# A split-precision MLP tower on eight cores: the first layer's later chunks in halves, and one bank for two output pieces

## The diff under test

In the first layer, chunks 4 to 7 are loaded and split in halves of 512 columns, as chunks 1 to 3 were, and x is loaded and split block by block (eight pieces for six). In the last layer, the second row block's columns 512 to 1024, which were two pieces of 256 columns in banks of their own all the way, are now one matmul of 512 columns in bank 3 for chunks 0 to 17. For chunks 18 to 23 they are two pieces of 256 columns in banks 4 and 5, which start from zero. A new VectorE step, add_base, adds bank 3 and the output bias into SBUF, and the two pieces add this in place of the bias.

```diff
-Z_PIECES = ((0, 0, 512, 0), (0, 512, 1024, 1), (1, 0, 512, 2), (1, 512, 768, 3), (1, 768, 1024, 4))
+Z_PIECES = ((0, 0, 512, 0), (0, 512, 1024, 1), (1, 0, 512, 2), (1, 512, 768, 4), (1, 768, 1024, 5))
+WHOLE = (1, 512, 1024, 3)
+Z_MAIN = Z_PIECES[:3] + (WHOLE,)
...
-X_PIECES = ((0, 1), (1, 2), (2, 3), (3, 4), (4, 6), (6, 8))
-HALVED = 4
-LEAD = (((0, 0, 256), (0, 256, 512), (0, 512, D))
-        + tuple((c, lo, lo + 512) for c in range(1, HALVED) for lo in (0, 512))
-        + tuple((c, 0, D) for c in range(HALVED, K)))
+X_PIECES = tuple((k, k + 1) for k in range(K))
+LEAD = ((0, 0, 256), (0, 256, 512), (0, 512, D)) + tuple((c, lo, lo + 512) for c in range(1, K) for lo in (0, 512))
...
+        base = x_prod[:, 0:N // R, :].rearrange("p a r -> p (a r)")
...
                 for p in pieces:
-                    nc.tensor.matmul(z_out(p), hi, w_hi_part[:, p[1]:p[2]], start=q == 0, stop=False)
+                    nc.tensor.matmul(z_out(p), hi, w_hi_part[:, p[1]:p[2]], start=q == first, stop=False)
                     nc.tensor.matmul(z_out(p), hi, w_lo_part[:, p[1]:p[2]], start=False, stop=False)
...
-            wait_bank_read(pe, TILES - BANKS + len(Z_PIECES) - 1)
-            for q in range(3 * K - TAIL):
+            wait_bank_read(pe, TILES - BANKS + max(p[3] for p in Z_PIECES))
+            for q in range(tail):
...
-                    last = z_step(q, [p for _, p in pieces_of(r)])
+                    last = z_step(q, main_pieces(r))
...
-                    last = z_step(q, [piece])
+                    last = z_step(q, [piece], 0 if piece in Z_MAIN else tail)
...
             def add_out_bias(i):
                 piece = Z_PIECES[i]
+                _, lo, hi, _ = piece
+                bias = out_bias[:, lo:hi]
+                if piece not in Z_MAIN:
+                    dve.wait_ge(base_ready, 1)
+                    bias = base[:, lo - WHOLE[1]:hi - WHOLE[1]]
                 dve.wait_ge(z_done, i + 1)
-                nc.vector.tensor_tensor(z_out(piece), z_out(piece), out_bias[:, piece[1]:piece[2]],
-                                        ALU.add).then_inc(z_biased, 1)
+                nc.vector.tensor_tensor(z_out(piece), z_out(piece), bias, ALU.add).then_inc(z_biased, 1)
+
+            def add_base():
+                dve.wait_ge(cross_ready, K)
+                wait_chunk_used(dve, TILES + 3 * K - TAIL - 1)
+                nc.vector.tensor_tensor(base, z_out(WHOLE), out_bias[:, WHOLE[1]:WHOLE[2]],
+                                        ALU.add).then_inc(base_ready, 1)
...
             dve.wait_ge(ln_loaded, 48)
+            add_base()
             for i in (0, 1):
```

More of the change, by code:

```diff
@@ L150, in rec_tower @@
         z_done = sem("z_done")
+        base_ready = sem("base_ready")
         z_biased = sem("z_biased")
@@ L165, in z_out, with main_pieces @@
             return bank[:, b, 0:hi - lo]
-        def pieces_of(r):
-            return [(i, p) for i, p in enumerate(Z_PIECES) if p[0] == r]
+        def main_pieces(r):
+            return [p for p in Z_MAIN if p[0] == r]
         def wait_tile(eng, t):
@@ L352, in _, with z_step @@
                 last.then_inc(chunk_done, 1)
-            def z_step(q, pieces):
+            tail = 3 * K - TAIL
+            def z_step(q, pieces, first=0):
                 act, k, r = dest[NORMED[q // K]], q % K, pieces[0][0]
@@ L360, in z_step @@
                 for p in pieces:
-                    nc.tensor.matmul(z_out(p), hi, w_hi_part[:, p[1]:p[2]], start=q == 0, stop=False)
+                    nc.tensor.matmul(z_out(p), hi, w_hi_part[:, p[1]:p[2]], start=q == first, stop=False)
                     nc.tensor.matmul(z_out(p), hi, w_lo_part[:, p[1]:p[2]], start=False, stop=False)
                 for p in pieces:
-                    last = nc.tensor.matmul(z_out(p), lo, w_hi_part[:, p[1]:p[2]], start=False, stop=q == 3 * K - 1)
-                return last
-            wait_bank_read(pe, TILES - BANKS + len(Z_PIECES) - 1)
-            for q in range(3 * K - TAIL):
+                    last = nc.tensor.matmul(z_out(p), lo, w_hi_part[:, p[1]:p[2]], start=False,
+                                            stop=q == (tail - 1 if p is WHOLE else 3 * K - 1))
+                return last
+            wait_bank_read(pe, TILES - BANKS + max(p[3] for p in Z_PIECES))
+            for q in range(tail):
                 if q % K == 0:
@@ L374, in _ @@
                 for r in range(RT):
-                    last = z_step(q, [p for _, p in pieces_of(r)])
+                    last = z_step(q, main_pieces(r))
                 last.then_inc(chunk_done, 1)
             for i, piece in enumerate(Z_PIECES):
-                for q in range(3 * K - TAIL, 3 * K):
+                for q in range(tail, 3 * K):
                     if i == 0:
                         pe.wait_ge(w_ready, split_count(TILES + q))
-                    last = z_step(q, [piece])
+                    last = z_step(q, [piece], 0 if piece in Z_MAIN else tail)
                 last.then_inc(z_done, 1)
```

## The program it belongs to

```python
# x: 2048 x 1024; all weights 1024 x 1024 but out_w, 3072 x 1024; all float32
linear_out = x @ linear_w + linear_b
deep_out = silu(x @ deep1_w + deep1_b)
deep_out = silu(deep_out @ deep2_w + deep2_b)
cross_term = x * (x @ cross_w.T) + cross_b
cross_out = cross_term @ proj_w + proj_b
combined = concatenate([linear_out, deep_out, cross_out], axis=-1)
combined = (combined - bn_mean) * rsqrt(bn_var + BN_EPS) * bn_gamma + bn_beta
out = silu(combined @ out_w + out_b)
out = (out - mean(out)) * rsqrt(var(out) + LN_EPS) * ln_gamma + ln_beta   # by rows
```

## Baseline

| what | value |
|---|---|
| time, median of 3 runs | 198.6 us (198.05 to 198.74) |
| the profiled execution's own time | 197.6 us |
| span of the profiled core | 195.8 us (eight cores: 194.4 to 195.8) |
| TensorE busy | 186.0 us, 95% of the span |
| VectorE, ScalarE busy | 128.4 us, 110.6 us |
| granted TensorE clock, the profiled core's mean | 0.986 |
| TensorE busy from 31 to 180 us | 149 of 149 us |
| DMA share and rate, 23 to 27 us | 1.02 and 0.95; 353 and 324 GB/s |
| split of a whole first-layer chunk | ScalarE 1.06 us, VectorE 1.23 us |
| split of half a first-layer chunk | ScalarE 0.63 us, VectorE 0.69 us |
| first layer, chunk 4's ScalarE split starts / chunk 7's | 18.68 us / 26.41 us |

### Its profile

One profiled execution on the slowest core, in us unless ns is written; L12 is line 12 of the kernel. 1 busy time (PEld: TensorE's weight loads), 2 busy tenths in 40 slices (PEclk: granted clock), 3 DMA queues, 4 the chain that ended last, 5 costly groups with the idle time before them and its releaser, 6 DMA issues.

```text
span 195.8 us, 2784 instructions; the slowest of 8 cores (194.4 to 195.8 us)
## 1 busy us (share of the span) xinstructions
PE 186.0 (95%) x1028; PEld 161.0 (82%) x1028; DVE 128.4 (66%) x194; ACT 110.6 (57%) x186; POOL 13.1 (7%) x24
## 2 busy tenths in 40 slices
PE   7899999999999999999999999999999999999940
PEld 7688878888888888888888888888888888888940
DVE  1274659679999778789867676943454345433774
ACT  3365559799997766889666766644324432322020
POOL 2480000200000000000000000000000000000311
PEclk9999999999999999999999999999999999999995
DMA  3999998979987845546886556688666650000023
GB/s 40 297 292 300 337 325 282 269 182 324 289 208 226 278 147 196 197 136 223 276 229 200 175 189 206 212 241 228 186 202 202 172 173 0 0 3 0 0 107 107
DMA packets 13533, 37.47 MB, mean 191 GB/s; under 512 B 1344, under 2 KB 5056, under 8 KB 13520
## 3 DMA queue, kind: packets, MB, share of 16 engines
q1 hardware_dynamic: 13056, 35.66, 58.8%
q0 software_dynamic: 464, 1.64, 3.1%
HBM read 36.25 MB, written 1.05 MB: 190 GB/s over the span
## 4 chain that ended last, share of the span: by engine, by line
PE 77%; DMA 10%; DVE 4%; SPq 2%; ACT 2%; issue 1%; POOL 1%; POOLq 1%; DVEq 0%; ACTq 0%
PE bank L287 32%; PE bank L292 16%; DMA w_raw<-stream 10%; PE bank L361 10%; PE bank L362 10%; PE bank L364 10%; DVE stats L579 1%; SPq L271 1%; DVE bank L572 1%; ACT w_split L395 1%; SPq L252 1%; DVE w_split L495 1%; POOLq L85 1%; POOL rstd L655 1%; ACT y L482 1%
## 5 line engine op out<-in xcount | busy, mean ns | idle before, releaser
L503 DVE TENSOR_TENSOR w_split<-w_raw,w_split 128x1024 fp32r<-128x1024 f32 x56 | 68.5, 1224 | 35.8 <-ACT w_split L403 35.8
L403 ACT ACTIVATE w_split<-w_raw 128x1024 fp32r<-128x1024 f32 x56 | 58.8, 1053 | 29.3 <-PE bank L364 29.2
L287 PE MATMUL bank<-x_split,w_split 128*128 128x512 f32 x192 | 63.1, 398 | 1.0 <-ACT w_split L395 1.0
L292 PE MATMUL bank<-x_split,w_split 128*128 128x256 f32 x192 | 45.0, 280 | 0.3 <-DVE w_split L495 0.3
L287 PEld LDWEIGHTS bank<-x_split,w_split 128*128 128x128 f32 x192 | 34.2, 188 | 8.2 <-ACT w_split L395 1.8
L292 PEld LDWEIGHTS bank<-x_split,w_split 128*128 128x128 f32 x192 | 34.2, 189 | 3.1 <-DVE w_split L495 0.9
L287 PE MATMUL bank<-h_split,w_split 128*128 128x512 f32 x64 | 22.0, 396 | 0.0
L287 PE MATMUL bank<-cross_split,w_split 128*128 128x512 f32 x64 | 22.0, 396 | 0.0
L495 DVE TENSOR_TENSOR w_split<-w_raw,w_split 128x512 fp32r<-128x512 f32 (+2 forms) x13 | 10.6, 816 | 10.6 <-ACT w_split L395 10.5
L292 PE MATMUL bank<-h_split,w_split 128*128 128x256 f32 x64 | 16.5, 279 | 0.0
L292 PE MATMUL bank<-cross_split,w_split 128*128 128x256 f32 x64 | 16.5, 279 | 0.0
(11 more groups left out here) (64 smaller groups left out, 236.1 us busy)
## 6 DMA issues: line engine op xcount, KB each, us to landing
w_raw<-stream SPq DMA_DIRECT2D x60, 512.0 KB, 4.7
w_raw<-stream SPq DMA_DIRECT2D x7, 256.0 KB, 6.9
x_raw<-x_t SPq DMA_DIRECT2D x4, 128.0 KB, 6.3
x_raw<-x_t SPq DMA_DIRECT2D x2, 256.0 KB, 10.2
out_bias<-rows POOLq DMA_DIRECT2D x1, 512.0 KB, 6.9
ln_gamma<-rows POOLq DMA_DIRECT2D x1, 512.0 KB, 7.7
ln_beta<-rows POOLq DMA_DIRECT2D x1, 512.0 KB, 9.8
out<-y SPq DMA_DIRECT2D x2, 256.0 KB, 2.3
```

The source lines that it names most:

```text
L287: return nc.tensor.matmul(bank[:, b, :], w, act[:, k, :, :].rearrange("p h r -> p (h r)"), start=k == 0, stop=k == K - 1)
L292: return nc.tensor.matmul(bank[:, b, 0:R], w, act[:, k, 0, :], start=False, stop=False)
L403: nc.scalar.activation(w_split[:, c % SPLIT, 0, :], w_raw[:, c % RAW, :], ACT.Copy).then_inc(w_hi, 1)
L503: nc.vector.tensor_tensor(w_split[:, c % SPLIT, 1, :], w_raw[:, c % RAW, :], w_split[:, c % SPLIT, 0, :].bitcast(F32), ALU.subtract).then_ ...
```

## Expected

The prediction took TensorE to set the time, busy without a break from 31 to 180 us. It summed 198.6 - 0.8 (first layer) - 0.15 (merge) = 197.65 us, stated as 197.7 us, range 197.0 to 198.6.

## On the chip

Run time went down by 0.69%.

The kernel after the change takes 197.16 us (median of 11 runs; before, beside it, 198.52 us). The ratio is 0.9931, with a 95% interval of 0.9908 to 0.9954: 1.4 us faster, with 0.9 to 1.8 us inside the interval. A few executions took 214 us or more, with two cores at a granted clock near 0.85; ratios and intervals leave such slow ones out, and so a ratio can differ by about 0.001 from the quotient of the two medians beside it.

A forecast was written before the change was run, and what follows sets the result against it.

The forecast's parts named there:

- The step on the merge: Last layer: merging removes three matmuls in each of 18 chunks but columns stay, so at most 0.01 us a chunk, 0.15 us.
- The step on the first layer: First layer: splitting halves closes TensorE's gaps of 0.33 us at chunk 4 and 0.45 us at chunk 7, saving 0.8 us.
- six more DMA issues: First layer loads: extra issues of 0.5 to 0.7 us each, expected not to set the landings; unchanged DMA bandwidth would.
- busy without a break from 31 to 180 us: TensorE after the first layer: each microsecond the first layer ends earlier should come off the whole time.
- The added VectorE step: Last layer: the new addition of 512 columns costs about 0.7 us, off the path while TensorE multiplies the first tail piece.
- The tail: End of the last layer: claimed to keep its work, with no saving counted.
- The way to a slower kernel that was named: First layer: last loads land 1 to 2 us later, TensorE waits longer for chunk 7, kernel takes 199.4 us.

## Looking back

### Why the prediction was right in its total and wrong in two of its steps

**The main cause** of the 1.4 us is the last layer's merge of two 256-column matmuls into one of 512. With the merge alone the kernel took 197.32 us against 198.61 us, ratio 0.9937 (0.9912 to 0.9962); with the first layer's halves alone it took 198.64 us, ratio 1.0000 (0.9979 to 1.0022); with both, 0.9931. The forecast of 197.7 us lay near the measured 197.16 us by luck, because two errors nearly cancelled: the merge was put at 0.15 us and gives 1.3 us, the halves were put at 0.8 us and give little or nothing (by the mean span of the eight cores over all executions that the ratio counts, 195.53 us against 195.68 us, 0.15 us with a standard error of 0.06).

**The step on the merge was mis-sized.** It said that the columns set the cost, since a 512-column matmul starts 0.23 us before its successor and a 256-column one 0.11 to 0.12 us, so that at most 0.01 us a chunk is left, 0.15 us in all. That sum was wrong by its own distances: 2 x 0.12 - 0.23 = 0.01 us is what one merged pair can save, and a chunk has three of them, which makes 0.5 us over 18 chunks.

Two rounded distances hid the rest. The distance over a whole chunk, from one chunk's first matmul to the next one's, would have shown it: before it was 2.78 us. A matmul of 512 columns in a row of its like starts 0.227 us before the next (1.36 us for six), one of 256 columns 0.120 us (1.44 us for twelve), so 256 columns more cost 0.107 us, which is one column each cycle of the granted clock of 1.00 (2.4 GHz), and the 12 x 512 columns of a chunk are 2.56 us. So 0.22 us of each chunk were not columns; they go with its 15 matmuls, each of which has a weight load. With 12 matmuls a chunk takes 2.72 us, with 18 (another 512 columns cut in two) 2.82 us. That is 13 to 15 ns a matmul above its columns in all three; no run separates the matmul's share from its weight load's.

The 0.07 us that the merge saves per chunk have two parts. In the row block with the merge, three pairs made into three single matmuls save 0.037 us, and three further cuts there cost 0.035 us, so a cut costs 12 ns in its own place. The other 0.03 us lie in the other row block, whose six 512-column matmuls were untouched and went from 1.39 to 1.36 us; behind twelve short matmuls they took 1.39 us as well, so this part is paid once a chunk, whether three matmuls are cut or six. Why 512-column matmuls run more slowly behind short ones is not settled.

The Trainium skill, page "TensorE: Matmul & The Clock Gate", section "Back-to-back issue gap", puts an isolated warm matmul, apart from a stream of weight loads and matmuls such as this kernel runs, at its columns plus 2.5 ns; by that, which is an estimate, the merge would save 18 x 3 x 2.5 ns = 0.14 us. The trace of this stream does not agree: it shows 1.27 us.

**The step on the first layer failed three times.** It said that the halves close two gaps, of 0.33 us at chunk 4 and 0.45 us at chunk 7, and so save 0.8 us.

First, it read both from the slowest core alone. Of the eight cores of that profile only three had a gap of over 0.1 us at chunk 4 and only that one had one at chunk 7. Where there was a gap at chunk 4 the halves did close it (with the merge alone seven of eight cores had one, with the halves none of 16), but the idle time came back elsewhere in the first layer: eight of the 16 cores with halves waited 0.2 to 1.2 us at chunk 6, which TensorE needs whole. From its first matmul to the end of the first layer TensorE's gaps added up to 1.50 us in the mean of 24 cores with the old pieces and to 1.45 us in the mean of the 16 with halves.

Second, it held that six more DMA issues would not delay the landings, as loads are issued ten microseconds ahead. Chunk 8's load was issued about 2 us later (17.2 us in two profiles with halves against 14.8 to 15.2 us in three with the old pieces, means of cores), and its split, which waits for the landing, began 0.85 us later.

Third, it held that a first layer that ends earlier moves everything behind it, as TensorE was busy without a break from 31 to 180 us. Busy is not the same as having slack. Tile 12 starts 11.2 us after the end of the first layer, and its chunk is ready 15.4 us after ScalarE begins to split chunk 8: ScalarE and VectorE have to work off the results of the first layer's eight tiles in between. So TensorE waits as soon as the first layer ends less than 4.2 us after chunk 8's split begins. The cores bear this out one by one: in six profiles all 16 cores with a distance below 4.25 us waited 0.15 us or more, and none of the 32 others more than 0.04 us. With the old pieces this distance was 4.8, 5.1 and 5.3 us in the means of three profiles, and the wait 0.06, 0.00 and 0.00 us; with the halves it was 4.1 and 4.0 us, and the wait 0.36 and 0.48 us. Halving brought the first layer's end forward by 0.2 us in the mean of these profiles (31.3 to 31.1) and chunk 8's split back by 0.85 us (26.25 to 27.10 in the same means), and in them the wait took what was won.

**How far that explanation is shown.** With chunk 12's split moved ahead in the changed kernel, the wait at tile 12 went on every core, so its cause is shown. What that wait costs the kernel is not shown: the ratio was 0.9934 (0.9908 to 0.9960), against 0.9931 without the move, and a gain of 0.3 us would fit inside that interval. On two of eight cores TensorE waited for chunk 13 in its place. In the kernel before, where no core's distance was below 4.8 us in that profile, the same move changed nothing (ratio 1.0003). Whether the halves would be worth anything with more slack there stays open. So does the reason for the later chunk 8: with the chunks split in halves but loaded whole, and no issue more than before, its load was issued at 15.4 us and its split still began at 26.8 us, between 26.25 and 27.10; the ratio of 0.9982 (0.9958 to 1.0005) fits either reason.

**The smaller steps held.** The added VectorE step, which was forecast at 0.7 us and off the path, took 0.68 us and was done 1.1 us before the first piece's last matmul let VectorE add that piece's bias:

```profile
173.05 0.68 DVE L589 TENSOR_TENSOR x_prod<-bank,out_bias 128x512 f32<-128x512 f32 x1
174.83 0.70 DVE L583 TENSOR_TENSOR bank<-bank,out_bias 128x512 f32<-128x512 f32 x1 [1.10 <-PE bank L369]
```

The tail, from that bias to the last matmul, kept its work: 12.43 us against 12.36 us. The way to a slower kernel that was named, loads that land 1 to 2 us later and make the kernel 0.8 us slower, was real in kind (chunk 8 came 0.8 to 1.0 us later in these profiles) and too small to cost more than the halves won.

### What to carry to other kernels

Where TensorE is saturated, count the matmuls and not only the columns, and measure the period of a whole repeated unit: here two matmuls of 256 columns made into one saved 24 ns each time, 1.3 us in 54 places, of which a little over half lay in the places themselves and the rest in the matmuls behind them. Before you expect that a gain at the start reaches the end, look for the place behind it with the least slack, which is one where an instruction became ready just before TensorE came to it, and look at all cores, since one core's gaps may be its own.

### What was not expected of the hardware

A matmul's surroundings change its rate with the clock granted in full. Six 512-column matmuls took 1.36 us where all neighbours were as long, and 1.39 us behind a row block with 256-column ones. That was 1.39 us behind twelve short matmuls as behind six. So the cost of cutting 512 columns in two, for each of the three matmuls cut, was 24 ns for a chunk's first such piece and 11 ns for a second one.
